# Start of a fused CIN tower: constant products, order of the s and t loads, and two transposes moved

**Profiler page.** One profiled execution on the slowest core, in us unless ns is written; L12 is line 12 of the kernel. 1 busy time (PEld: TensorE's weight loads), 2 busy tenths in 40 slices (PEclk: granted clock), 3 DMA queues, 4 the chain that ended last, 5 costly groups with the idle time before them and its releaser, 6 DMA issues.

```text
span 1525.8 us, 15924 instructions
## 1 busy us (share of the span) xinstructions
PE 1477.5 (97%) x4784; PEld 830.2 (54%) x4784; DVE 1418.4 (93%) x1027; ACT 553.3 (36%) x464; POOL 980.4 (64%) x624
## 2 busy tenths in 40 slices
PE   6599998999999999999999999999999999999999
PEld 4254554555555555555555555555555555555567
DVE  7167998999999999999999999999999999999972
ACT  2033333343333434343333333343343333343346
POOL 7788888886988888888858887588848810000000
PEclk9799999999999999999999999999999999999999
DMA  3768959687778778786888788687877877665500
GB/s 113 158 144 204 225 136 235 167 194 181 192 189 206 188 199 192 178 198 177 195 190 205 185 192 200 175 186 179 203 186 205 189 195 200 162 191 121 140 1 1
DMA packets 112136, 266.01 MB, mean 174 GB/s; under 512 B 20677, under 2 KB 46741, under 8 KB 112089
## 3 DMA queue, kind: packets, MB, share of 16 engines
q1 hardware_dynamic: 90592, 257.33, 65.4%
q0 software_dynamic: 19840, 5.30, 4.8%
q10 hardware_dynamic: 1674, 3.00, 0.9%
HBM read 190.23 MB, written 8.21 MB: 130 GB/s over the span
## 4 chain that ended last, share of the span: by engine, by line
PE 89%; DVE 4%; DMA 4%; SPq 1%; ACT 1%; issue 1%; ACTq 0%; DVEq 0%
PE ps L634 55%; PE ps L644 27%; PE ps L622 2%; DVE unit_ring L1087 2%; DMA t_tiles<-hidden 1%; DMA s_tiles<-x_rows 1%; PE ps L616 1%; DVE low_ring L1129 1%; DMA left_tiles<-x_rows 1%; PE ps L765 1%; DVE s_tiles L1219 1%; PE ps L767 1%; PE ps L766 1%; PE ps_x L573 1%; PE ps L609 0%
## 5 line engine op out<-in xcount | busy, mean ns | idle before, releaser
L550 POOL DMA_INDIRECT emb<-in_tbl,ids_ring x605 | 971.2, 1605 | 200.3 <-issue 184.3
L634 PE MATMUL ps<-unit_ring,w_sb 128*128 128x512 f32 (+1 forms) x2048 | 931.0, 597 | 12.7 <-DVE unit_ring L1087 10.6
L1087 DVE TENSOR_TENSOR unit_ring<-s_tiles,t_tiles 128x1024 f32<-128x1024 f32 (+1 forms) x512 | 738.5, 1482 | 37.2 <-DMA t_tiles<-hidden 30.2
L634 PEld LDWEIGHTS ps<-unit_ring,w_sb 128*128 128x128 f32 (+1 forms) x2048 | 386.2, 190 | 428.1 <-issue 396.2
L913 ACT ACTIVATE high_ring<-unit_ring 128x1536 fp32r<-128x1536 f32 (+1 forms) x256 | 323.6, 1271 | 497.0 <-DVE unit_ring L1087 485.9
L1129 DVE TENSOR_TENSOR low_ring<-unit_ring,high_ring 128x1536 fp32r<-128x1536 f32 (+1 forms) x256 | 379.5, 1483 | 2.1 <-ACT high_ring L913 1.9
L644 PE MATMUL ps<-high_ring,w_high 128*128 128x512 f32 x640 | 355.2, 555 | 1.6 <-DVE low_ring L1129 1.6
L644 PE MATMUL ps<-low_ring,w_high 128*128 128x512 f32 x640 | 252.2, 394 | 0.0
L644 PE MATMUL ps<-high_ring,w_low 128*128 128x512 f32 x640 | 249.4, 390 | 0.0
L1087 DVE TENSOR_TENSOR unit_ring<-x_tiles 124x1536 f32<-124x1536 f32 x124 | 209.4, 1749 | 9.1 <-PE ps L634 5.5
L644 PEld LDWEIGHTS ps<-high_ring,w_high 128*128 128x128 f32 x640 | 120.9, 189 | 79.8 <-issue 54.9
(11 more groups left out here) (78 smaller groups left out, 329.0 us busy)
## 6 DMA issues: line engine op xcount, KB each, us to landing
s_tiles<-x_rows SPq DMA_DIRECT2D x160, 512.0 KB, 9.3
x_tiles<-x_rows SPq DMA_DIRECT2D x155, 468.0 KB
t_tiles<-hidden SPq DMA_DIRECT2D x124, 512.0 KB, 13.3
left_tiles<-x_rows SPq DMA_DIRECT2D x120, 128.0 KB
emb<-in_tbl,ids_ring POOLq DMA_INDIRECT x605
x_rows<-x_stage SPq DMA_DIRECT2D x15, 256.0 KB
x_rows<-x_stage SPq DMA_DIRECT2D x15, 192.0 KB
x_tiles<-x_rows SPq DMA_DIRECT2D x90, 28.0 KB
```

Source lines behind the costliest of these rows:

```text
L550: nc.gpsimd.indirect_dma_start(out=emb[i % EMBS][:, f * D:(f + 1) * D], out_offset=None, in_=tables[f], in_offset=bass.IndirectOffsetOnAxi ...
L634: mm = nc.tensor.matmul(acc[:, q * BANK:(q + 1) * BANK], weights[0:rows, order.index(pair), :], unit_ring[0:rows, slot, n * len(banks) + a ...
L1087: nc.vector.tensor_tensor(out[:, 0:len(unit) * len(banks), :], operand(left, [a for a, _ in unit]), operand(right, [b for _, b in unit]), ...
```

**Timings so far.**

| what | value |
|---|---|
| median of three runs | 1527.56 us (1522.28 to 1531.25) |
| the profiled execution, its own time | 1527.59 us |
| its span in the profile | 1525.8 us |
| TensorE busy (PE) | 1477.5 us, 97% |
| VectorE (DVE) | 1418.4 us, 93% |
| GpSimd (POOL) | 980.4 us, 64% |
| ScalarE (ACT) | 553.3 us, 36% |
| TensorE's share of the chain that ended last | 89% |
| granted TensorE clock, mean of the span | 0.987 |

**Computes.**

```python
e = jnp.stack([tbl_f[ids[:, f]] for f in range(39)], axis=1)      # 2048 x 39 x 16
def _cin_layer(h, h0, W, b):
    z = jnp.einsum('bhd,bmd->bhmd', h, h0)
    z = z.reshape(z.shape[0], -1, z.shape[-1])
    y = jnp.einsum('oc,bcd->bod', W, z) + b[None, :, None]
    return jax.nn.relu(y)
y0 = _cin_layer(e, e, W0, b0)                                     # 128 outputs
next_hidden, direct0 = (y0[:, :64, :], y0[:, 64:, :])
direct1 = _cin_layer(next_hidden, e, W1, b1)                      # 128 outputs
z = jnp.sum(jnp.concatenate([direct0, direct1], axis=1), axis=-1)
h = jnp.concatenate([z, dense_ctx], axis=1)
h = jnp.maximum(h @ W_top1 + b_top1, 0.0)
h = jnp.maximum(h @ W_top2 + b_top2, 0.0)
y = h @ W_top3
```

**Patch.** Four edits at the start of the kernel. (1) Before layer 0 of tile 0, TensorE runs 3 x 2 calls of keep_busy instead of 4 x 4, and they stand ahead of the whole layer instead of behind its first step; after the layer there are 4 + 3 calls instead of 6 + 8, and the wait between them is on the first t tile instead of on the second evacuation (one call is one 512-column float32 product, two instructions in the trace). (2) The s loads of the first half are issued when x tile 2, the fourth in order, has landed, instead of right after the x loads. (3) The four t tiles of tile 0's halves are loaded by SyncE's queue from one copy of hidden; before, ScalarE evacuated hidden a second time into its upper rows and issued tiles 1 and 3 itself. SyncE no longer waits for t tile 1 before it issues the x loads of the second half. (4) The transposes of tile 1 stand after step 0 instead of step 1 of layer 1 (tile 0, first half), and those of tile 2 after step 1 of layer 1 (tile 0, second half) instead of after the following layer 0; ScalarE's staging and SyncE's write of tile 2 move with them.

```diff
--- before.py
+++ after.py
@@ -143,9 +143,7 @@
 
 REDUCE_AT = 1
 
-FIRST_HOOK = 1
-
-FIRST_T = ((0, 2), (1, 3))
+FIRST_HOOK, SECOND_HOOK = 0, 1
 
 AHEAD = NBANK
 
@@ -256,7 +254,7 @@
         high_ring = sb("high_ring", [P, SPLIT_BANKS, BANK], F32R)
         low_ring = sb("low_ring", [P, SPLIT_BANKS, BANK], F32R)
 
-        hidden = sb("hidden", [P, COLS])
+        hidden = sb("hidden", [H1, COLS])
         direct0 = sb("direct0", [P, COLS])
         direct1 = sb("direct1", [P, HALVES, COLS])
         w0_sb = sb("w0_sb", [P, len(PLAIN0), OUT])
@@ -357,7 +355,6 @@
         plains_used = sem("plains_used")
         splits_used = sem("splits_used")
         hidden_ready = sem("hidden_ready")
-        hidden_twice = sem("hidden_twice")
         l0_evacuated = sem("l0_evacuated")
         l1_evacuated = sem("l1_evacuated")
         sums0 = sem("sums0")
@@ -413,10 +410,9 @@
             return bass.AP(rows.tensor, rows.offset + k * (D * P) + h * COLS,
                            [[0, UY], [RX * D * P, VX], [1, COLS]])
 
-        def t_view(j, again=False):
-
-            rows = hidden[H1:P, :] if again else hidden[0:H1, :]
-            return rows[j:H1:RY, :].unsqueeze(1).broadcast_to([UY, VX, COLS])
+        def t_view(j):
+
+            return hidden[j:H1:RY, :].unsqueeze(1).broadcast_to([UY, VX, COLS])
 
         @block.sync
         def _(sp):
@@ -499,37 +495,43 @@
                 for k in ks:
                     sp.dma_start(s_tiles[:, k, :], s_view(0, 1, k)).then_inc(s_loaded[k], 16)
 
-            def load_t(i, h, js=range(RY)):
+            def load_t(i, h):
                 sp.wait_ge(hidden_ready, 2 * i + h + 1)
-                for j in js:
+                for j in range(RY):
                     sp.dma_start(t_tiles[:, h, j, :], t_view(j)).then_inc(t_loaded[h][j], 16)
 
 
             write_first_x()
             load_first_x()
+            sp.wait_ge(x_loaded[X_ORDER[3]], LANDED[X_ORDER[3]])
             load_s(0, 0)
-            load_t(0, 0, FIRST_T[0])
+            load_t(0, 0)
             sp.wait_ge(feat_zeroed, 2)
-            sp.wait_ge(t_loaded[0][FIRST_T[1][0]], 16)
             load_second_x()
             sp.dma_start(feat_b[0:D, :], dense_t).then_inc(dense_in, 16)
             write_x(1)
             load_x(1, 0, FIRST_L1.units)
             load_second_s(*S_FREE[0])
-            load_t(0, 1, FIRST_T[0])
+            load_t(0, 1)
             load_second_s(*S_FREE[1])
             load_x(1, 1, L1_ODD.units)
             load_t(1, 0)
+            write_x(2)
             load_s(1, 0, 0, L1_ODD)
 
-            with sp.Fori(1, TILES - 1) as i:
-                write_x(i + 1)
+            def tile(i):
+
                 load_x(i + 1, 0, before(i, L1_EVEN).units)
                 load_t(i, 1)
                 load_s(i, 1, i, L1_EVEN)
                 load_x(i + 1, 1, before(i, L1_ODD).units)
                 load_t(i + 1, 0)
                 load_s(i + 1, 0, i, L1_ODD)
+
+            tile(1)
+            with sp.Fori(2, TILES - 1) as i:
+                write_x(i + 1)
+                tile(i)
             i = TILES - 1
             load_t(i, 1)
             load_s(i, 1, i, L1_EVEN)
@@ -685,9 +687,8 @@
                     if step == hook_at and hook is not None:
                         hook()
 
-            def layer0(i, turn, h, hook=None, hook_at=0):
-                layer(ps_0[h], STEPS0, ROWS0, (w0_sb, None, None), (PLAIN0, None), before(i, turn), turn,
-                      hook=hook, hook_at=hook_at)
+            def layer0(i, turn, h):
+                layer(ps_0[h], STEPS0, ROWS0, (w0_sb, None, None), (PLAIN0, None), before(i, turn), turn)
 
             def layer1(i, turn, split_first=False, hook=None, hook_at=0):
                 layer(ps_1, STEPS1, P, (w1_sb, w1_high, w1_low), (PLAIN1, SPLIT1), before(i, turn), turn,
@@ -702,14 +703,15 @@
             pe.wait_ge(weights_split, 1)
             def as_x_arrives():
 
-                for j in X_ORDER[:-1]:
+                for j in X_ORDER[:3]:
                     pe.wait_ge(x_loaded[j], LANDED[j])
-                    keep_busy(4)
-
-            layer0(0, PROLOGUE, 0, hook=as_x_arrives, hook_at=0)
-            keep_busy(6)
-            pe.wait_ge(hidden_twice, 1)
-            keep_busy(8)
+                    keep_busy(2)
+
+            as_x_arrives()
+            layer0(0, PROLOGUE, 0)
+            keep_busy(4)
+            pe.wait_ge(t_loaded[0][0], 16)
+            keep_busy(3)
 
             def layer0_odd(i, turn=L0_ODD):
                 if not (isinstance(i, int) and i == 0):
@@ -724,9 +726,9 @@
                 pe.wait_ge(l0_evacuated, i * HALVES + 1)
                 layer0(i, L0_EVEN, 0)
 
-            def layer1_odd(i, turn=L1_ODD, split_first=False):
+            def layer1_odd(i, turn=L1_ODD, split_first=False, hook=None, hook_at=0):
                 pe.wait_ge(l1_evacuated, i * HALVES + 2)
-                layer1(i, turn, split_first)
+                layer1(i, turn, split_first, hook, hook_at)
 
             def next_x(i, n, count):
                 pe.wait_ge(x_staged, i)
@@ -736,9 +738,8 @@
             layer1_even(0, FIRST_L1, hook=lambda: next_x(1, 1, 16 * F), hook_at=FIRST_HOOK)
             layer0_odd(0, FIRST_L0_ODD)
             layer0_even(0)
-            layer1_odd(0)
+            layer1_odd(0, hook=lambda: next_x(2, 0, 16 * (POOLED + F)), hook_at=SECOND_HOOK)
             layer0_odd(1)
-            next_x(2, 0, 16 * (POOLED + F))
             layer1_even(1)
             layer0_even(1)
             layer1_odd(1)
@@ -920,14 +921,6 @@
                 nc.scalar.activation(feat_b[H1:P, bass.ds(i * P, P)], direct0_sums[0:H1, :],
                                      ACT.Copy).then_inc(sums0_moved, 1)
 
-            def load_first_t(h):
-
-                nc.scalar.activation(hidden[H1:P, :], ps_0[h][0:H1, :], ACT.Relu, bias=b0_sb[0:H1])\
-                    .then_inc(hidden_twice, 1)
-                act.wait_ge(hidden_twice, h + 1)
-                for j in FIRST_T[1]:
-                    act.dma_start(t_tiles[:, h, j, :], t_view(j, again=True)).then_inc(t_loaded[h][j], 16)
-
             def evacuate0(i, turn, tile, h):
 
                 for j in range(RY):
@@ -937,8 +930,6 @@
                         act.wait_ge(t_loaded[1][j], tile * 16)
                 act.wait_ge(plains_used, before(i, turn).plains + C0.plains)
                 nc.scalar.activation(hidden[0:H1, :], ps_0[h][0:H1, :], ACT.Relu, bias=b0_sb[0:H1]).then_inc(hidden_ready, 1)
-                if isinstance(tile, int) and tile == 0:
-                    load_first_t(h)
                 if h == 0 and not (isinstance(tile, int) and tile == 0):
 
                     act.wait_ge(sums0, tile)
@@ -976,16 +967,13 @@
                 act.wait_ge(x_written, i * (16 * X_WRITES))
                 stage_x(i)
 
-            def tile(i, staged_at=None):
-
-                if staged_at is None:
+            def tile(i, staged=False):
+
+                if not staged:
                     next_x(i + 1)
                 highs1(i, L1_EVEN, slice(0, AHEAD))
                 evacuate0(i, L0_ODD, i, 1)
-                if staged_at is not None:
-                    highs1(i, L1_EVEN, slice(AHEAD, staged_at))
-                    next_x(i + 1)
-                highs1(i, L1_EVEN, slice(AHEAD if staged_at is None else staged_at, None))
+                highs1(i, L1_EVEN, slice(AHEAD, None))
                 move_sums0(i)
                 evacuate1(i, L1_EVEN, 0)
                 highs1(i, L1_ODD, slice(0, AHEAD))
@@ -1002,9 +990,12 @@
             highs1(0, L1_ODD, slice(0, AHEAD))
             evacuate0(0, L0_EVEN, 1, 0)
             move_sums0(0)
-            highs1(0, L1_ODD, slice(AHEAD, None))
+            staged_at = AHEAD * (SECOND_HOOK + 2)
+            highs1(0, L1_ODD, slice(AHEAD, staged_at))
+            next_x(2)
+            highs1(0, L1_ODD, slice(staged_at, None))
             evacuate1(0, L1_ODD, 1)
-            tile(1, staged_at=AHEAD)
+            tile(1, staged=True)
             with act.Fori(2, TILES - 1) as i:
                 tile(i)
             i = TILES - 1
```

**Outcome.** Run time went down by 1.1%.

The kernel takes 1509.67 us (1508.86 to 1511.39) against 1527.01 us of the kernel before: a ratio of 0.9889, 95% interval 0.9858 to 0.992. The prediction was 1510 us.

The account below looks back on a forecast made before the run. TensorE was taken as busy without a gap after 300 us, so time saved earlier should reach the end. 12 + 2 + 4 = 18 us off 1527.6 gave 1509.6, called 1510 us, range 1500 to 1520.

Parts of the forecast that it names:

- the two places: Start of the kernel: the prologue, minus 12 and 2 us, and tile 2's earlier transposes, about 4 us back.
- Layer 0 of tile 0 earlier: Prologue: with fewer constants and x at 53 to 55 us, 24 products end near 69 instead of 81.6: minus 12 us.
- t in one queue: Prologue: the second evacuation (1.11 us) goes and t tile 1 comes second in one queue: minus 2 us.
- Tile 2: Transposes 40 us earlier; of the 5.2 us TensorE lost in 200 to 300 us, about 4 come back.
- What could have sent it to 1529 us: Layer 0 at low clock, up to 10 us more; t queues 15.57 us. Ends at 1529; same 0.09, slower 0.02.

**Why the prediction was right.**

The kernel went from 1527.0 to 1509.7 us, and the prediction was 1510, as 12 us from an earlier layer 0 of tile 0, 2 us from t, and 4 us from the transposes of tile 2. It had the two places right, the constants ahead of layer 0 and the wait for s in tile 1. That the sum came within 1 us is in part luck: the first term was 3.3 us too large, and the stretch of the last one gave 3.8 us more than predicted, by a second wait and slow products that the prediction did not price. By events on TensorE the gain is 8.7 for the start of layer 0, 1.8 for t, 1.0 lost again behind it, and 7.8 from 128 us to the transposes of tile 3, 17.3 us in all.

The main cause, half of the gain: before, TensorE ran 32 instructions on constants for 15 us ahead of the first real products of tile 0, which began at 71.13 us, although VectorE had begun on their operands at 57.78. With these constants alone put back into the changed kernel it took 1518.2 us, 8.5 more. The other half is two waits of TensorE in layer 1 of the second halves of tiles 0 and 1, 3.74 us for t near 154 us and 4.36 us for s near 247, each with slow products behind it; after the change no wait in this stretch is longer than 1.5 us.

- *Layer 0 of tile 0 earlier: 12 us predicted, 8.7 measured* (71.13 to 62.41 us). The prediction had twelve constant instructions begin on the first x tiles and take 5.5 us, x in VectorE's hands at 53 to 55 us because s was kept out of its queue, and the 24 products end near 69 us, so that they would have begun at 58.5. The step that failed is the way from the first x tile to the products. The constants began at 54.53 us and took 6.89, since they started at the low clock (granted 0.50 in 54.5 to 56.5 us), and the left part, four short instructions that stand ahead of the 24, took 1.06 more. Keeping s back did not matter to TensorE: with s issued at once again, everything else as in the changed kernel, the time from the issue of x to the first real products was the same within 0.3 us (21.5 against 21.8), and the kernel took 1508.2 us, no longer.
- *t in one queue: 2 us predicted.* From layer 0's products to layer 1's first 23.6 us became 21.8, and with two queues again in the changed kernel 23.9: the term was right at its place. About 1 us of the lead of 10.5 us was given back by 118 us: fewer constants in the wait for t left TensorE two gaps of 2.5 us, and the first six products of layer 1 took 4.51 us instead of 2.81 (granted clock 0.91 in 80 to 100 us, 1.00 before). The Trainium skill (DMA: Bandwidth & Descriptors, "Issuing engines are not separate DMA queues") says that transfers begun by different engines run on the same 16 transfer engines and interleave, so that a second issuer saves only issue time; these runs are in line with it, as the second issuer brought no gain. It also needed a second evacuation of 1.11 us first, and what that and the issuer cost each was not separated.
- *Tile 2: 4 us predicted.* The stretch from 128 us to the transposes of tile 3 gave 7.8 us: 2.8 up to 188 us, where the wait for the second half's t was, which the prediction didn't price, and 5.0 behind it. The missing piece is the clock: after the waits of 3.74 and 4.36 us, six products took 4.45 and 5.46 us instead of the 2.84 that follow a short wait, 4.2 us in all on top of 8.1 us of waiting. The granted clock while they ran was 0.59 in 154 to 158 us and 0.50, the lower of the two levels, in 247.3 to 252 us; over 240 to 270 us it was 0.89 before and 1.00 after. The Trainium skill (TensorE: Matmul & The Clock Gate, "Part 1: The HAM clock gate") has TensorE fall from 2.4 to 1.2 GHz when idle; the trace agrees for these two waits.
- *Which edit ends these waits.* The prediction gave the last term to the transposes of tile 2. Moved alone in the kernel before, they give 4.9 us (1521.4 against 1526.3), and the wait for s is gone. Put back in the changed kernel they cost 0.9 us, which is within the scatter, and together with those of tile 1 2.5 us. The wait for t goes only with t in one queue and the earlier transposes of tile 1 together: with two queues again it was 2.27 us, with the transposes of tiles 1 and 2 put back 2.53, with those of tile 2 alone put back it was gone. So the terms overlap. What the traces show of it is when the transfer engines were busy: before, all the time around these waits (share 1.01 in 150 to 180 us, 0.97 in 210 to 240) and under half between them (0.44 in 180 to 210); after, 0.99 in 180 to 210 us and 0.63 in 210 to 240. That several edits bring loads forward out of the crowded stretches, and each takes part of the same wait, is read from this and not tried edit by edit. Constants cut alone do not end the waits: layer 0 starts at 62.8 us, yet they stay at 2.98 and 3.88 us and the kernel takes 1519.4 us.
- *What could have sent it to 1529 us*, by the prediction: layer 0 at the low clock for want of constants, and t late behind s. Neither came. Behind the twelve constants the 24 products took 10.57 us, as before (10.46). T tile 0 landed 4.7 us after its issue, and it was t, not s, that VectorE waited for.
- *A new bound.* The moved transposes of tile 2 stand close behind GpSimd's gather of tile 2. TensorE waited 0.89 us ahead of them in the changed kernel and 3.60 us with s issued at once, where it arrived earlier; the four products of layer 1 behind that longer wait took 3.08 us instead of 1.88. The profile names no releaser; the program leaves the gather as the likely one.

How the overlap at the wait for s divides among the t queue, the earlier layer 0 and tile 1's transposes is open; each was not tried alone, and neither were the fewer constants behind layer 0 without those ahead of it.

**What to carry to other kernels.**

Fillers that keep TensorE's clock up stand in its list like work: put them ahead of the operands' arrival, no more than reach to it, and compare their end with the time at which the next operand was formed. A wait of TensorE can cost, besides its length, slow products behind it, so read the row after the wait too. Where several edits shorten the same wait, one edit's value from adding it alone (4.9 us) and from taking it out (0.9 us) can differ widely; try both before an edit is called worthless or essential.

**What the runs showed of the hardware.**

- Waits of 0.4 to 1.9 us left TensorE at full speed in the traces of these runs (2.8 us for six direct products of layer 1); waits of 3.3 to 4.4 us were followed by slow ones (4.3 to 5.5 us). Between 2.1 and 3.1 us both were seen: 2.81 us behind waits of 2.11, 2.53, 2.98 and 3.09 us, 4.5 us behind 2.27, 2.44 and 2.65.
- Behind some twenty microseconds of idling, the twelve constants took 6.80 to 8.30 us over the runs, so the start of layer 0 scatters by up to 1.5 us for that alone.
- The kernel with the long waits scattered more: over four executions each, 1522.3 to 1531.3 us before and 1508.9 to 1511.4 after. With the wait near 247 us alone taken away it was 1518.4 to 1523.1 over ten. That the waits are the reason is not shown.
